# The pass between the two graphs, made in groups of seven tiles that every engine takes in turn

### What does this kernel compute?

```python
h  = layernorm(x) @ W_layer.T + b_layer
v  = leaky_relu((h @ w_a1.T + b_a1)[src] + (h @ w_a2.T + b_a2)[dst], 0.01)
x1 = x + segment_sum(segment_softmax(v, src) * h[dst], src)      # first graph
xn = layernorm(x1)
hg = xn @ W_gat                       # 4 heads x 4 experts
a  = segment_softmax(leaky_relu(a_src[s] + a_dst[d], 0.2), d)    # second graph
scores = layernorm(segment_sum(hg[s] * a, d) + b_gat) * gamma + beta, mean over heads
g  = softmax of the two best scores, 0 for the other experts
out = x1 + sum_e g[e] * (gelu(xn @ W1[e] + b1[e]) @ W2[e] + b2[e])
```

### What was edited?

The 98 tiles are taken in 14 groups of seven, and every engine is a group or two behind the one before it: VectorE makes x1 and the statistics of group g, ScalarE takes the square root of group g, copies the turned tiles of group g - 2 out of PSUM and normalises group g - 1, TensorE projects group g - 1 and turns group g, SyncE stores. x is loaded into six buffers, from the last chunk of the first graph on; x1 is written beside the sums and not over them. The loops over groups are unrolled. The gather indices and the products for the gate table's weights are made among the sorting units, during the first graph. In DRAM, x1 and the turned tiles lie in rows of 7 KB (one partition's share of a group) and y in rows of 8 KB (one partition's share of two tiles). In the diff, longer runs of removed lines are left out; they stand in the kernel above.

```diff
-        x1_rows = dram("x1_rows", (PADDED, D))
-        xT_tiles = dram("xT_tiles", (TILES, P, 2 * P))
+        x1_rows = dram("x1_rows", (TILES // SEVEN, P, SEVEN * D))
+        xT_tiles = dram("xT_tiles", (TILES // SEVEN, P, SEVEN * D))
         gate_table = dram("gate_table", (PADDED, GW_IN))
-        y_rows = dram("y_rows", (PADDED, EXPERTS * D))
+        y_rows = dram("y_rows", (GROUPS, P, EXPERTS * 2 * D))
...
+        x_first = [7040 + SEVEN * D * i for i in range(4)] + [1920 + SEVEN * D * i for i in range(2)]
+        x1s = [WK[:, i:i + SEVEN * D].rearrange("p (t d) -> p t d", d=D) for i in x_first]
+        turned7 = [R1[:, g * SEVEN * ROW:g * SEVEN * ROW + SEVEN * D] for g in range(SEVENS)]
+        bn1 = R1[:, FREE:FREE + 6 * TILES].rearrange("p (t s) -> p t s", s=6)
+        rden = R1[:, FREE + 600:FREE + 600 + TILES]
+        table7 = [R1[:, FREE + 700 + g * SEVEN * GW_IN:FREE + 700 + (g + 1) * SEVEN * GW_IN] for g in range(SEVENS)]
...
+            def load_x(g):
+                s = g % X_RING
+                if g >= X_RING:
+                    sp.wait_ge(x1_out[s], 16 * (g // X_RING))
+                n = SEVEN if g < SEVENS - 1 else SEVEN - 1
+                sp.dma_start(x1s[s][:, 0:n, :], x_tiles[:, SEVEN * g:SEVEN * g + n, :]).then_inc(residual_in[s], 16)
+                if n < SEVEN:
+                    sp.dma_start(x1s[s][0:LAST, n, :], a["x"][(TILES - 1) * P:, :]).then_inc(residual_last, 16)
             table_view = gate_table.rearrange("(t p) w -> p t w", p=P)
...
+            sp.wait_ge(early_idx_ready, 1)
+            sp.wait_ge(summed, (CHUNKS - 1) * C)
+            for g in range(X_RING):
+                load_x(g)
+            for g in range(SEVENS + 2):
+                if g < SEVENS:
+                    sp.wait_ge(residual_used, g + 1)
+                    sp.dma_start(x1_rows[g], x1s[g % X_RING].rearrange("p t d -> p (t d)")).then_inc(x1_out[g % X_RING], 16)
+                    if g >= 2 and X_RING <= g + 4 < SEVENS:
+                        sp.wait_ge(norm_ready, SEVEN * (g - 1))
+                        load_x(g + 4)
+                if g >= 2:
+                    sp.wait_ge(table_ready, g - 1)
+                    sp.dma_start(table_view[:, (g - 2) * SEVEN:(g - 1) * SEVEN, :],
+                                 table7[g - 2].rearrange("p (t w) -> p t w", t=SEVEN)).then_inc(table_out, 16)
+                    sp.wait_ge(xT7_ready, 4 * (g - 1))
+                    sp.dma_start(xT_tiles[g - 2], turned7[g - 2]).then_inc(xT7_out[g - 2 >= 4], 16)
...
             def load_xe(g):
-                sp.dma_start(xe[:, g % 2].rearrange("p t k n -> p t (k n)"),
-                             xT_tiles[2 * g:2 * g + 2, :, :].rearrange("t p n -> p t n")).then_inc(xe_in[g % 2], 16)
-            y_view = y_rows.rearrange("(g t p) (e d) -> g e p t d", t=2, p=P, d=D)
-            x1_view = x1_rows.rearrange("(g t p) d -> g p t d", t=2, p=P)
+                for t in range(2):
+                    sp.dma_start(xe[:, g % 2, t].rearrange("p k n -> p (k n)"), tile_of(xT_tiles, 2 * g + t)
+                                 ).then_inc(xe_in[g % 2], 16)
             def store_y(n):
+                e = n % EXPERTS
                 sp.wait_ge(y_copied, n + 1)
-                sp.dma_start(y_view[n // 4, n % 4], ystage[:, n % 4]).then_inc(y_out[n % 4], 16)
+                sp.dma_start(y_rows[n // EXPERTS, :, e * 2 * D:(e + 1) * 2 * D],
+                             ystage[:, n % 4].rearrange("p t d -> p (t d)")).then_inc(y_out[n % 4], 16)
...
-                sp.dma_start(yin[s], y_rows[2 * g * P:2 * (g + 1) * P, :].rearrange("(t p) w -> p t w", p=P)).then_inc(fin_in[s], 16)
-                sp.dma_start(x1in[s], x1_view[g]).then_inc(fin_in[s], 16)
+                sp.dma_start(yin[s].rearrange("p e t d -> p (e t d)"), y_rows[g]).then_inc(fin_in[s], 16)
+                for t in range(2):
+                    sp.dma_start(x1in[s][:, t, :], tile_of(x1_rows, 2 * g + t)).then_inc(fin_in[s], 16)
...
+            for g in range(SEVENS + 3):
+                if g < SEVENS:
+                    part = slice(g * SEVEN, (g + 1) * SEVEN)
+                    act.wait_ge(moments_ready, g + 1)
+                    act.activation(rstd[:, part], stat[:, part, 1], ACT.Sqrt, bias=eps[:, :]).then_inc(deviations, 1)
+                if 2 <= g < SEVENS + 2:
+                    for b in range(4):
+                        part = slice(512 * b, min(512 * b + 512, SEVEN * D))
+                        act.wait_ge(norm_turned, 4 * (g - 2) + b + 1)
+                        act.copy(turned7[g - 2][:, part], ps[:, part]).then_inc(xT7_ready, 1)
+                if 1 <= g < SEVENS + 1:
+                    act.wait_ge(scales_ready, g)
+                    for z in range(SEVEN):
+                        t = (g - 1) * SEVEN + z
+                        act.activation(turned7[g - 1][:, z * D:(z + 1) * D], x1s[(g - 1) % X_RING][:, z, :], ACT.Identity,
+                                       bias=shift[:, t:t + 1], scale=rstd[:, t:t + 1]).then_inc(norm_ready, 1)
+                if g >= 3:
+                    act.wait_ge(table_summed, g - 2)
+                    act.copy(table7[g - 3], ps7[(g - 3) % 2]).then_inc(table_ready, 1)
...
+            def scales(part, signal):
+                link(dve.reciprocal(rstd[:, part], rstd[:, part]))
+                dve.scalar_tensor_tensor(shift[:, part], stat[:, part, 0], -1.0, rstd[:, part], ALU.mult, ALU.mult).then_inc(signal, 1)
...
+                yield from index_units(FK[:, 0:GATE_TILES], GATE_TILES, 0, early_idx, WK[:, 1920:],
+                                       lambda ins: link(ins, Tally(early_idx_ready)))
+                yield
+                dve.wait_ge(gate_w_in, 48)
+                for w in range(2):
+                    link(dve.tensor_tensor(att_prod[:, :, :], gate_w[:, :, 0:HE], att[:, w:w + 1, :].broadcast_to([P, 2, HE]), ALU.mult))
+                    link(dve.tensor_reduce(gate_w[:, :, HE + 4 * w:HE + 4 * w + 4],
+                                           att_prod[:, :, :].rearrange("p k (h e) -> p k h e", e=EXPERTS), AX.X, ALU.add))
+                dve.engine_nop().then_inc(gate_w_ready, 1)
...
-            gather_index(FK[:, 0:GATE_TILES], GATE_TILES, 0, FI[:, 0:GATE_TILES], WK,
-                         lambda ins: ins.then_inc(gate_idx_ready, 1))
...
+            dve.wait_ge(added, GNN.steps)
             link(dve.tensor_scalar(rden, ACC[:, :, D], 1e-30, None, ALU.max))
             link(dve.reciprocal(rden, rden))
...
+            def residual(g):
+                s = g % X_RING
+                tiles = range(SEVEN * g, SEVEN * g + SEVEN)
+                dve.wait_ge(residual_in[s], 16 * (g // X_RING + 1))
+                if g == SEVENS - 1:
+                    dve.wait_ge(residual_last, 16)
                 for z, t in enumerate(tiles):
...
+                    done.add(dve.scalar_tensor_tensor(x1s[s][:, z, :], ACC[:, t, 0:D], rden[:, t:t + 1], x1s[s][:, z, :],
+                                                      ALU.mult, ALU.add))
                 dve.wait_ge(dve_done, done.n)
...
+                dve.memset(brought[0:1, 3:4], 0.0).then_inc(residual_used, 1)
                 for z, t in enumerate(tiles):
...
+                    done.add(dve.bn_stats(bn1[:, t, :], x1s[s][:, z, :]))
+                dve.wait_ge(dve_done, done.n)
+                statistics(bn1, slice(SEVEN * g, SEVEN * g + SEVEN))
+                dve.engine_nop().then_inc(moments_ready, 1)
+            def scales_of(g):
+                dve.wait_ge(deviations, g + 1)
+                scales(slice(SEVEN * g, SEVEN * g + SEVEN), scales_ready)
+            for g in range(SEVENS):
+                residual(g)
+                if g == 0:
+                    dve.tensor_copy(FI[:, 0:GATE_TILES].bitcast(I32), early_idx.bitcast(I32)).then_inc(gate_idx_ready, 1)
+                else:
+                    scales_of(g - 1)
+            scales_of(SEVENS - 1)
...
+            for g in range(SEVENS):
+                if g:
+                    project_seven(g - 1)
+                turn_seven(g)
+            project_seven(SEVENS - 1)
```

More of the change, by code:

```diff
@@ L83 @@
 HALF = W // 2
+SEVEN = 7
+X_RING = 6
 MIX_RING = 9
@@ L220, in program @@
         FI = sb("FI", [P, 1280])
-        S, E, A = WK[:, 0:4112], WK[:, 4112:11792], WK[:, 11792:17552]
         sort_bufs = [WK[:, 1920 + i * W:1920 + (i + 1) * W] for i in range(2)]
@@ L293, in program @@
         hot_ready, summed, added = sem("hot_ready"), sem("summed"), sem("added")
-        residual_in = [sem(f"residual_in{s}") for s in range(2)]
+        residual_in = [sem(f"residual_in{s}") for s in range(X_RING)]
         residual_last = sem("residual_last")
-        residual_used, x1_out = sem("residual_used"), sem("x1_out")
+        residual_used, x1_out = sem("residual_used"), [sem(f"x1_out{s}") for s in range(X_RING)]
+        moments_ready, deviations, scales_ready = sem("moments_ready"), sem("deviations"), sem("scales_ready")
+        early_idx_ready = sem("early_idx_ready")
```

(159 more changed lines are left out.)

### What did one profiled run look like?

The page is one execution under the profiler, slowest core; times in us unless marked ns, Lnnn a source line. Parts: engine busy times, 40 slices in busy tenths (PEclk is TensorE's granted clock), DMA queues, the critical chain, the costliest instruction groups (busy, mean ns, idle before and its releaser), DMA issues.

```text
span 5196.8 us, 56510 instructions
## 1 busy us (share of the span) xinstructions
PE 3511.3 (68%) x13829; PEld 2436.6 (47%) x13829; DVE 3358.1 (65%) x7383; ACT 1997.5 (38%) x5391; POOL 3024.1 (58%) x3037
## 2 busy tenths in 40 slices
PE   0443355666666666667656627899888988898985
PEld 0332223333333333333333316777676767676874
DVE  8988866666666666665555573266666666565468
ACT  0321155655656565656656523222222221121121
POOL 0000177777777777777777710677777777776001
PEclk9866677787878777777777765799999999999897
DMA  3211244333343333334444435322222222221079
GB/s 115 70 48 37 63 108 105 104 102 103 103 104 103 103 103 101 100 99 105 106 106 106 106 118 182 95 46 47 40 67 42 45 42 42 42 46 41 25 290 355
DMA packets 325044, 489.14 MB, mean 94 GB/s; under 512 B 77067, under 2 KB 248022, under 8 KB 324748
## 3 DMA queue, kind: packets, MB, share of 16 engines
q0 software_dynamic: 128928, 271.00, 22.1%
q1 hardware_dynamic: 195820, 214.78, 12.3%
HBM read 368.67 MB, written 116.87 MB: 93 GB/s over the span
## 4 chain that ended last, share of the span: by engine, by line
DVE 28%; PE 25%; POOL 24%; issue 12%; DVEq 6%; ACT 3%; DMA 2%; SPq 0%; ACTq 0%; POOLq 0%
POOL MEM L606 23%; PE ps L1615 16%; DVE MEM L1187 6%; DVEq L1174 4%; DVE MEM L868 2%; DVE MEM L870 2%; PE ps L1686 2%; PE ps L1674 2%; DVE MEM L881 1%; DVE MEM L1027 1%; ACT hot L705 1%; POOL MEM L591 1%; DVE MEM L882 1%; PE ps L1643 1%; PE ps L1557 1%
## 5 line engine op out<-in xcount | busy, mean ns | idle before, releaser
L591 POOL DMA_INDIRECT MEM<-h_table,MEM x1856 | 1812.4, 977 | 1170.7 <-DVE MEM L978 605.6
L1615 PE MATMUL ps<-MEM,hot 128*128 128x257 f32 x3712 | 1385.5, 492 | 352.5 <-DVE MEM L1187 290.7
L606 POOL DMA_INDIRECT MEM<-gate_table,FI x1122 | 1170.9, 1044 | 612.2 <-issue 341.6
L1187 DVE SCALAR_TENSOR_TENSOR MEM<-MEM,FI,ps 128x257 f32 x1856 | 894.9, 482 | 725.8 <-PE ps L1615 443.0
L1615 PEld LDWEIGHTS ps<-MEM,hot 128*128 128x128 f32 x3712 | 745.4, 232 | 934.1 <-ACT hot L705 517.4
L705 ACT ACTIVATE hot<-hot,FI 128x128 f32<-128x128 f32 x1856 | 889.1, 479 | 2.1
L684 ACT ACTIVATE hot<-iota_row,FI 128x128 f32<-128x128 f32 x1856 | 735.8, 396 | 367.1 <-PE ps L1615 340.1
L1674 PE MATMUL ps<-MEM 128*128 128x256 f32 x3136 | 770.8, 402 | 27.8 <-DMA MEM<-xT_tiles 27.8
L1686 PE MATMUL ps<-MEM 128*128 128x256 f32 x3136 | 746.4, 393 | 7.3 <-ACT MEM L754 7.3
L754 ACT ACTIVATE MEM<-ps,b_cols 128x256 f32<-128x256 f32 x784 | 323.8, 471 | 967.6 <-PE ps L1674 967.3
L1674 PEld LDWEIGHTS ps<-MEM 128*128 128x128 f32 x3136 | 619.1, 202 | 124.3 <-DMA MEM<-in_b 21.9
(11 more groups left out here) (283 smaller groups left out, 3154.0 us busy)
## 6 DMA issues: line engine op xcount, KB each, us to landing
y_rows<-MEM SPq DMA_DIRECT2D x196, 256.0 KB, 2.2
MEM<-y_rows SPq DMA_DIRECT2D x49, 1024.0 KB, 7.9
MEM<-h_table,MEM POOLq DMA_INDIRECT x1856, 2.8
h_table<-MEM SPq DMA_DIRECT2D x196, 128.5 KB, 2.7
MEM<-gate_table,FI POOLq DMA_INDIRECT x1122
x_rows<-MEM SPq DMA_DIRECT2D x7, 1792.0 KB, 14.7
xT_tiles<-MEM SPq DMA_DIRECT2D x14, 896.0 KB, 4.1
MEM<-xT_tiles SPq DMA_DIRECT2D x49, 256.0 KB
```

The source lines that it names most:

```text
L591: pool.indirect_dma_start(rings[c % 2][:, j, :], None, h_table, bass.IndirectOffsetOnAxis(ap=GI.bitcast(I32)[:, q:q + 1], axis=0)).then_in ...
L606: pool.indirect_dma_start(GR[:, c % GATE_RING, j, :], None, gate_table, bass.IndirectOffsetOnAxis(ap=FI.bitcast(I32)[:, q:q + 1], axis=0)) ...
L1187: dve.scalar_tensor_tensor(target, target, falls[:, p, j:j + 1], ps[:, at:at + ROW], ALU.mult, ALU.add).then_inc(added, 1)
L1615: pe.matmul(ps[:, at:at + ROW], hot[:, q % HOTS, :], rings[p][:, j, :], start=True, stop=True).then_inc(summed, 1)
```

### What were the times without the change?

| | us |
|---|---|
| median of 3 runs | 5193.0 (5190.38 to 5201.29) |
| the profiled execution, its own time | 5198.58 |
| its span | 5196.8 |
| busy in the span: PE, DVE, POOL, ACT | 3511.3, 3358.1, 3024.1, 1997.5 |
| GpSimd's 1,122 gathers of the gate table, busy, and idle before them | 1170.9 and 612.2 |
| a ScalarE copy of 128x256 out of PSUM (L651) | 0.359 |
| TensorE's last wait for turned tiles, at 4983.92 us in the chain | 12.01 |

### What was expected?

TensorE's pace at the lower clock was to bound the stretch between the graphs: 19 + 144 + 12 = 175 us in place of 236, about 61 less. With up to 10 us from longer rows: 5122 us, range 5090 to 5142.

### Did it help?

Faster: a run takes 1.6% less time than it did.

The median fell from 5195.98 us to 5114.16 us (8 runs of each; 5110.21 to 5119.11 after); the ratio is 0.9843, with a 95% interval of 0.9832 to 0.9853. The profiled execution has a span of 5113.3 us against 5196.8 us, 83.5 us less.

What follows compares the result with a forecast made beforehand.

Steps and rivals of the forecast that it cites:

- the pass: The stretch from the first graph's last step to the second graph's first gather: 175 us in place of 236.
- What bounds: Between the graphs: the stretch lies wholly on the path, so an earlier first gather moves nearly everything behind it.
- The lead: Start of the stretch between the graphs: about 19 us until the first normalised tile, two groups of residuals on VectorE.
- The cycle of a group: TensorE's turning and projecting of one group of seven tiles, at the lower clock: 10 to 10.5 us.
- the sum: Forecast for the stretch between the graphs: about 19 us, 14 x 10.3 = 144 us and 12 us, together 175 us.
- the end: Close of the stretch between the graphs: 12 us for the last projection, its copy and store.
- The clock: Second case: shorter idle time lets TensorE keep the higher clock, a group about 8.5 us, gain near 85 us; three in ten.
- The longer rows: y, x1 and turned-tile traffic: longer rows and fewer descriptors may save up to 10 us of waits in the tail.
- What left the pass: Index making and weight products, taken out of the stretch between the graphs; no cost elsewhere was given.
- The ring of 17 us: Case for slower: ScalarE's order ties all engines together, a group 17 us or more, time 5205 us; slower 0.03.

### Why was the prediction right, and which steps of it missed?

The forecast was 5122 us, range 5090 to 5142, and 95% for faster. Measured were 5114.16 us.

- **The main cause** is that VectorE's residuals and statistics now run under TensorE's turning and projecting. With all residuals ahead of the first normalised tile again, and the rest of the change kept (only x1 is stored in pieces of 1 KB again), the kernel took 5207.94 us beside 5211.03 us of the kernel before: ratio 0.9995 against 0.9843. The first normalised tile then comes 97.0 us after the sums, and 15.7 us in the changed kernel (ScalarE's first tiles, first with the overlap undone and then in the changed kernel; start us, us):

```profile
3151.12 3.55 ACT L732 ACTIVATE MEM<-MEM,shift,rstd 128x256 f32<-128x256 f32 x7
```

```profile
3065.01 3.55 ACT L734 ACTIVATE MEM<-MEM,shift,rstd 128x256 f32<-128x256 f32 x7
```

  That difference, 81.3 us, is the size of the gain. Part of it is the price of the groups themselves, which the overlap hides: before, the same tile came 87.3 us after the sums with some 6.5 us of index making in it (what the pass grew by with this work put back), so the residual phase in groups takes, as an estimate from these figures, 97.0 - (87.3 - 6.5) = 16 us more than in one piece. Against an unbroken residual phase the overlap would thus be worth an estimated 65 us, and the missing index making and the store stop below make up most of the rest. No run had an unbroken phase beside the rest of the change.
- **What bounds**: that the first gather waits for the whole table and moves nearly all that follows held. From the last addition to the first gather it was 236.6 us and is 152.1 us, and the last gather, the fold of the sums and the last mixing moved along. The chain before and then after (start us, us, what): the last gather's landing, and the last mixes on VectorE.

```profile
4790.32 2.34 DMA MEM<-gate_table,FI
...
5141.61 47.10 DVE MEM L1471 x119
```

```profile
4711.03 2.25 DMA MEM<-gate_table,FI
...
4901.66 11.77 DMA MEM<-xT_tiles
...
5058.10 47.10 DVE MEM L1462 x119
```

- **The lead** was put at 19 us, two groups of residuals on VectorE, and measured 15.7 us. The estimate had VectorE at 7.5 us a group, by the length of each instruction, 0.48 and 0.41 us; seven additions in a row took 2.85 us and not 3.36, and a group 7.07 us.
- **The cycle of a group** was the mis-sized term: 10 to 10.5 us forecast, 9.25 us measured. Before, TensorE waited about 1 us in each group for the first normalised tile, which ScalarE made only after the table's copy, and then turned at ScalarE's pace, 3.64 us. Now the tiles are normalised during the projection ahead, the turning takes 3.23 us, and TensorE waits 0.52 us for the last copy (a turning before, then a projection after, with the wait ahead of it in brackets):

```profile
3186.52 3.64 PE L1633 MATMUL ps<-ident,MEM 128*128 128x128 f32 x14 [1.07 <-ACT MEM L639]
```

```profile
3083.51 6.17 PE L1636 MATMUL ps<-gate_w,MEM 128*128 128x24 f32 x28 [0.52 <-ACT MEM L729]
```

  At the lower clock a cycle takes about 9.75 us. Four of the 14 projections were shorter, 3.93 to 4.09 us and not 6.17 us, with a granted clock of 0.70 around one of them (3166 to 3174 us) and of 0.51 from 3074 to 3122 us; a cycle with one of them took 7.5 to 7.7 us. From the first normalised tile to the last projection's start it was 129.0 us where the sum had 144, and the end took 7.3 us where it had 12. Before, the same part also held a stop, in which the copies of turned tiles waited for a store, 11.83 us from its issue on, that stood behind the stores of x1, because there were only two buffers for turned tiles:

```profile
3138.12 6.68 SPq L491
3145.18 11.83 DMA xT_tiles<-MEM
3157.14 0.70 DVE MEM L1249
```

  L491 are the stores of x1, L1249 the copy. The forecast's sum left this stop out of the new pass without naming it. With a buffer for each of the 14 groups TensorE and ScalarE wait for no store, with the old rows in DRAM neither. In all the pass was forecast at 175 us and took 152.1 us.
- **The clock** was named as a second case, three in ten, with a group at about 8.5 us throughout and a gain near 85 us. In this trace it did not come: the mean granted clock from the first normalised tile on is 0.55 in both kernels. The gain came near 85 us for the other reasons given here. With the old rows in DRAM the profiled execution had 0.64 there, and 103.19 / 13 = 7.94 us a group.
- **The longer rows** in DRAM (7 KB for x1 and the turned tiles, 8 KB for y) were given up to 10 us in the tail, and the forecast of 5122 us counts all ten. That failed. With the old rows of 1 KB put back alone the kernel had the same ratio, 0.9843, although the packets went from 273,867 back to 325,162, and the wait for turned tiles in the tail is 11.77 us after, where it was 12.01 us. The 6.2 us by which the part behind the first gather is shorter are not shown to be a gain of the rows: in three later kernels, on a chip on which the kernel before took 5211.03 us, that part took 1918.9 us with the long rows and the overlap undone, 1924.6 us with the long rows and the indices made after the first graph, and 1923.1 us with the old rows. Where the 6.2 us come from stays open. The Trainium skill, "DMA: Bandwidth & Descriptors", section "Specifications", puts the least transfer for full line rate at 512 B. The old rows of 1 KB lie above that, and the equal ratios agree.
- **What left the pass**, the making of the indices and of the weight products, was taken as free where it went, the first graph. It was not: the changed kernel's first graph ended 7.2 us later. It was 2.6 us behind already ahead of the chunks that now make the indices, for which no cause is shown, 7.7 us behind them at their end, and 4.2 us at the start of the last of the 64 chunks but one. With the index making put back behind the first graph, the delay of these chunks was absent, the pass took 158.6 us, 6.5 us more, and the kernel stood at a ratio of 0.9849. Its first graph ended 1.2 and 3.2 us earlier than in two kernels on the same chip that make the indices early, so the move cost some 1 to 3 us there. About 3 us more came in the last chunk, where TensorE waited 7.4 us for the last gathered rows and 4.9 us before; the early loads of x lie there, but no run took them away, so this cause is only argued.
- **The ring of 17 us**, the strongest case for slower, was that ScalarE's order, the square root of group g before the copies of group g - 2, ties all engines together. It showed once, as the wait of 4.46 us ahead of TensorE's first projection, which was 1.01 us with all residuals first. Then the ring did not form: after the first four groups ScalarE's square root found its statistics ready, since VectorE needs 7.07 us a group (3057.82 to 3064.89 us) and ScalarE 81.75 / 14 = 5.8 us, both less than TensorE's 9.25 us.

The main step, the overlap, is shown; that the time came within 8 us of the forecast is in part luck. The pass took 23 us less than forecast, the first graph gave back 7.2 us that were not priced, and the 10 us counted for the rows did not come from them, while 6.2 us came in the tail without a known cause.

### What carries over to other kernels?

When a stage is a row of phases on different engines, the worth of interleaving them is read from how long the bounding engine stands idle ahead of its first piece of work, here 87 us, less the lead of the first groups, here 16 us; of these 71 us some 6.5 us belong to the indices that left the pass. The extra instructions of working in groups cost nothing here, where they lie under TensorE's work: the residual phase took 97.0 us in groups where it had taken 87.3 us with the indices in it, and only with the overlap undone does this reach the time. Work moved out of a stretch into an earlier one is to be priced there too, if its engine is near the path in the earlier one.

### What was not expected of the hardware?

The same ring of projection and turning, with TensorE busy for about nine tenths of the time, moved between the two clock levels from one projection to the next. The 28 passes of a projection take 6.17 us at a granted clock of about 0.50 (1.2 GHz) and 3.31 us in the fastest cases; the changed kernel had four shorter ones among 14, and so had the kernels with the indices made after the first graph and with all residuals first, while the profiled execution with the 1 KB rows had nine and so a pass 15 us shorter. In the three with four they started at the same distances, 27.1, 17.2 and 27.2 us within 0.1 us. TensorE had been idle for 17.7 us ahead of the first tile both in the changed kernel and in the one with nine, and for 24.5 and 99.0 us in the other two. What decides between the levels stays open.

The small statistics of VectorE hardly became shorter with their width: one took 0.17 us for 7 columns and 0.21 to 0.33 us for 98, so that 14 sets of seven cost about 20 us where one set had cost 2.3 us. They lie under TensorE's work here.
